# Run marking of a four-layer graph network moved beside other stages, and its lane loads placed in earlier ones

### Which function is being tuned?

```python
def segment_softmax(logits, seg, num_segments):
    m = jax.ops.segment_max(logits, seg, num_segments=num_segments)
    m = jnp.where(jnp.isfinite(m), m, 0.0)
    e = jnp.exp(logits - m[seg])
    s = jax.ops.segment_sum(e, seg, num_segments=num_segments)
    return e / s[seg]
...
h = jnp.maximum(_layernorm(x, axis=-1), 0.0)
x = x + _L0_gnn_ref(h, edge_index, ...)                 # mean over neighbours, twice
h = jnp.maximum(_layernorm(x, axis=-1), 0.0)
x = x + _L1_gnn_ref(h, edge_index, edge_attr_32, ...)   # attention, softmax by source
h = jnp.maximum(_layernorm(x, axis=-1), 0.0)
x = x + _L2_gnn_ref(h, edge_index, ...)                 # normalised sum
h = jnp.maximum(_layernorm(x, axis=-1), 0.0)
x = x + _L3_gnn_ref(h, edge_index, edge_attr_2, ...)    # attention, softmax by destination
```

### What does the change do?

`mark_runs` becomes a class `RunMarks`, whose parts run inside other stages. The instructions of the marks stay what they were.

- Destination: each of the four lane loads is issued by the SyncE queue within the source sort, at octets 16, 48, 80 and 112 of 131. The matmuls are put ahead of octet 16 of the third sum, the VectorE work beside that sum, and the row stores are issued at its octet 65.
- Source: the four lane loads are issued at the head of `start1`, and the marking is a stage of its own after `tables1`, which also stores the table (`store1` is gone).
- The buffer `tall` is narrower (128 columns in place of 196) in the first layer.

```diff
-def mark_runs(nc, name, k, r, record, width):
+class RunMarks:
+    def __init__(self, nc, k, r, record, lanes, loaded):
...
+    def load_part(self, sp, q):
+        part_of = slice(q * (CA // 4), (q + 1) * (CA // 4))
+        with self.nc.allow_non_contiguous_dma(reason="one word of each record"):
+            sp.dma_start(self.lanes[:, part_of], self.every[:, part_of]).then_inc(self.loaded, 16)
...
+    def sp(self, sp):
+        r = self.r
+        sp.wait_ge(self.rows_made, 4)
...
+            sp.dma_start(by_block(r.lane_rows[chunks, :]), self.turned16[0:n, low:high, :]).then_inc(self.stored, 16)
+            for h in range(r.heads):
+                sp.dma_start(by_block(r.far_rows[chunks, h * (P + 1):(h + 1) * (P + 1)]), self.far[0:n, low:high, :]).then_inc(self.stored, 16)
...
+    def pe(self, pe):
...
+        pe.wait_ge(self.loaded, 64)
+        nc.tensor.matmul(self.heads_ps[:, 0:CA], k.top_row[:], lanes[:], start=True, stop=True).then_inc(self.spread, 1)
...
+    def dve(self, dve):
...
+def mark_runs(nc, name, marks, stores):
...
         @block.sync
         def _(sp):
-            with nc.allow_non_contiguous_dma(reason="one word of each record"):
-                for q in range(4):
-                    part_of = slice(q * quarter, (q + 1) * quarter)
-                    sp.dma_start(lanes[:, part_of], every[:, part_of]).then_inc(loaded, 16)
...
+            for out, in_ in stores:
+                sp.dma_start(out, in_).then_inc(rows_stored, 16)
+            marks.sp(sp)
+            sp.wait_ge(rows_stored, 16 * len(stores))
+            marks.sp_end(sp)
...
@@ def sort_and_sum
                 held.sp(sp, o)
+                if o % (OCTETS // 4) == OCTETS // 8:
+                    marks.load_part(sp, o // (OCTETS // 4))
...
             terms.sp_end(sp)
+            sp.wait_ge(marks.loaded, 64)
...
@@ def sum_blocks
+        marks.buffers(at)
...
             for o in range(OCTETS):
                 held.sp(sp, o)
+                if o == OCTETS // 2:
+                    marks.sp(sp)
+            marks.sp_end(sp)
...
             for o in range(OCTETS):
+                if o == OCTETS // 8:
+                    marks.pe(pe)
                 held.pe(pe, pairs, parts, acc, o, into)
+
+        @block.vector
+        def _(dve):
+            marks.dve(dve)
...
@@ def node_stage
         @block.sync
         def _(sp):
+            if before:
+                before(sp)
             sp.wait_ge(finished, 1)
...
@@ def build
+        marks = [RunMarks(nc, k, r, record, sb(f"run_lanes_{n}", [P, CA]), nc.alloc_semaphore(f"run_lanes_{n}_in"))
+                 for r, record, n in zip(rows, (by_dst, by_src), ("dst", "src"))]
...
-        mark_runs(nc, "mark_dst", k, into, by_dst, 4)
-        mark_runs(nc, "mark_src", k, outof, by_src, 34)
...
-        node_stage(nc, "start1", k, start1, roots=1)
+
+        def load_lanes(sp):
+            for q in range(4):
+                marks[1].load_part(sp, q)
+        node_stage(nc, "start1", k, start1, roots=1, before=load_lanes)
         linear(nc, "tables1", k, wide, c.tables1, 196, c.tables1_bias, tall)
         keys_values = dram("keys_values", (NP, P))
-        node_stage(nc, "store1", k, lambda o: None, [(by_tile(keys_values), tall[:, :, 0:P])])
+        mark_runs(nc, "mark_src", marks[1], [(by_tile(keys_values), tall[:, :, 0:P])])
...
-            sum_blocks(nc, "gcn_sum", k, pairs, parts, acc, blocks[SRC], SRC)
+            sum_blocks(nc, "gcn_sum", k, pairs, parts, acc, blocks[SRC], SRC, marks[0])
```

More of the change, by code:

```diff
@@ L901, in _, with buffers, sp_end @@
                 step(v.tensor_tensor(pairs.firsts[:, c, 0:BLOCKS].rearrange("p (d s) -> p d s", d=NT), sums, whole, ALU.subtract))
-def mark_runs(nc, name, k, r, record, width):
+class RunMarks:
+    def __init__(self, nc, k, r, record, lanes, loaded):
+        self.nc, self.k, self.r, self.lanes, self.loaded = nc, k, r, lanes, loaded
+        self.every = record.rearrange("(p c) w -> p c w", p=P)[:, :, 1].bitcast(F32)
+        self.blocks = [(0, 3, P), (3, 4, CA - 3 * P)]
+    def load_part(self, sp, q):
+        part_of = slice(q * (CA // 4), (q + 1) * (CA // 4))
+        with self.nc.allow_non_contiguous_dma(reason="one word of each record"):
+            sp.dma_start(self.lanes[:, part_of], self.every[:, part_of]).then_inc(self.loaded, 16)
+    def buffers(self, at):
+        self.same, self.lone, self.part = at.sb("same", [P, CA]), at.sb("lone", [P, CA]), at.sb("part", [P, CA])
+        self.heads_ps, self.ends_ps, self.tiles_ps = at.ps("heads_ps", [P, 512]), at.ps("ends_ps", [P, 512]), at.ps("tiles_ps", [P, 512])
+        self.node_ps, self.turn_ps = self.tiles_ps[:, CA:CA + 4], at.ps("turn_ps", [P, 4, P])
+        self.turned, self.turned16, self.far = at.sb("turned", [P, 4, P]), at.sb("turned16", [P, 4, P], BF16), at.sb("far", [P, 4, P + 1])
+        self.spread, self.stepped, self.cleared = at.sem("spread"), at.sem("stepped"), at.sem("cleared")
+        self.lanes_turned, self.rows_made, self.stored = at.sem("lanes_turned"), at.sem("rows_made"), at.sem("stored")
+    def sp(self, sp):
+        r = self.r
+        sp.wait_ge(self.rows_made, 4)
+        for low, high, n in self.blocks:
+            chunks = slice(low * P, low * P + (high - low) * n)
+            by_block = lambda ap: ap.rearrange("(q c) f -> c q f", c=n)
+            sp.dma_start(by_block(r.lane_rows[chunks, :]), self.turned16[0:n, low:high, :]).then_inc(self.stored, 16)
+            for h in range(r.heads):
+                sp.dma_start(by_block(r.far_rows[chunks, h * (P + 1):(h + 1) * (P + 1)]), self.far[0:n, low:high, :]).then_inc(self.stored, 16)
+    def sp_end(self, sp):
+        sp.wait_ge(self.stored, 2 * 16 * (1 + self.r.heads))
+    def pe(self, pe):
+        nc, k, r, lanes = self.nc, self.k, self.r, self.lanes
+        nc.tensor.matmul(self.tiles_ps[:, 0:CA], k.steps[0:NT, 0:1].to_broadcast([NT, P]), r.past[:], start=True, stop=True).then_inc(self.spread, 1)
+        pe.wait_ge(self.loaded, 64)
+        nc.tensor.matmul(self.heads_ps[:, 0:CA], k.top_row[:], lanes[:], start=True, stop=True).then_inc(self.spread, 1)
+        nc.tensor.matmul(self.ends_ps[:, 0:CA], k.end_row[:], lanes[:], start=True, stop=True).then_inc(self.spread, 1)
+        for c in range(0, CA, P):
+            n = min(P, CA - c)
+            nc.tensor.matmul(self.node_ps[0:n, c // P:c // P + 1], lanes[:, c:c + n], k.top_row[:, 0:1], start=True, stop=False)
+            last = nc.tensor.matmul(self.node_ps[0:n, c // P:c // P + 1], r.past[:, c:c + n], k.steps[0:NT, 3:4], start=False, stop=True)
+        last.then_inc(self.spread, 1)
+        for c in range(0, CA, P):
+            n = min(P, CA - c)
+            last = nc.tensor.transpose(self.turn_ps[0:n, c // P, :], lanes[:, c:c + n], k.ident[:])
+        last.then_inc(self.lanes_turned, 1)
+    def dve(self, dve):
+        step = Steps(dve, self.stepped)
+        v = self.nc.vector
+        self.nc.vector.memset(self.r.link[:], 0.0).then_inc(self.cleared, 1)
+        self.nc.vector.memset(self.r.node[:], 0.0).then_inc(self.cleared, 1)
+        self.nc.vector.memset(self.far[:], FAR).then_inc(self.cleared, 1)
+        dve.wait_ge(self.spread, 4)
+        dve.wait_ge(self.cleared, 3)
+        heads, ends, tiles = self.heads_ps[:, 0:CA], self.ends_ps[:, 0:CA], self.tiles_ps[:, 0:CA]
+        step(v.tensor_copy(self.r.node[:, 0:3], self.node_ps[:, 0:3]))
+        step(v.tensor_copy(self.r.node[0:CA - 3 * P, 3:4], self.node_ps[0:CA - 3 * P, 3:4]))
+        step(v.tensor_copy(self.same[:], ends))
+        step(v.tensor_tensor(self.r.link[:, 1:CA], self.same[:, 0:CA - 1], heads[:, 1:CA], ALU.is_equal))
+        step(v.tensor_tensor(self.lone[:], self.same[:], heads, ALU.is_equal))
+        step(v.tensor_copy(self.part[:], tiles))
+        step(v.tensor_tensor(self.part[:, 0:CA - 1], self.part[:, 0:CA - 1], tiles[:, 1:CA], ALU.is_equal))
+        step(v.tensor_tensor(self.r.link[:, 1:CA], self.r.link[:, 1:CA], self.part[:, 0:CA - 1], ALU.mult))
+        step(v.tensor_scalar(self.part[:], heads, NONE, None, ALU.is_lt))
+        step(v.tensor_tensor(self.r.link[:, 0:CA], self.r.link[:, 0:CA], self.part[:], ALU.mult))
+        here, after = self.r.link[:, 0:CA], self.r.link[:, 1:CA + 1]
+        step(v.tensor_tensor(self.lone[:], self.lone[:], here, ALU.mult))
+        step(v.tensor_tensor(self.part[:], self.lanes[:], heads, ALU.is_equal))
+        step(v.tensor_tensor(self.r.ends[:, :, 0], self.part[:], here, ALU.mult))
+        step(v.tensor_tensor(self.part[:], self.lanes[:], self.same[:], ALU.is_equal))
+        step(v.tensor_tensor(self.part[:], self.part[:], after, ALU.mult))
+        step(v.tensor_tensor(self.same[:], self.part[:], self.r.ends[:, :, 0], ALU.mult))
+        step(v.tensor_tensor(self.r.ends[:, :, 1], self.part[:], self.same[:], ALU.subtract))
+        step(v.tensor_tensor(self.part[:], self.r.ends[:, :, 0], self.r.ends[:, :, 1], ALU.add))
```

(61 more changed lines are left out.)

### Where does the old version spend its time?

One profiled execution on the slowest core, in us unless ns is written; L12 is line 12 of the kernel. 1 busy time (PEld: TensorE's weight loads), 2 busy tenths in 40 slices (PEclk: granted clock), 3 DMA queues, 4 the chain that ended last, 5 costly groups with the idle time before them and its releaser, 6 DMA issues. The chain is left out here.

```text
span 4261.2 us, 97154 instructions
## 1 busy us (share of the span) xinstructions
PE 2874.1 (67%) x33372; PEld 2394.9 (56%) x33373; DVE 2373.3 (56%) x5708; ACT 812.3 (19%) x2097; POOL 2186.0 (51%) x2408
## 2 busy tenths in 40 slices
PE   4666664777777749999951466666459964666663
PEld 3545552666666638888841355555447753555553
DVE  7777776666666635555523466666420025666664
ACT  1222221333333321112110111111100011111111
POOL 1777771555555616767640377777000005777770
PEclk6555555666666665555555555555555555555555
DMA  2422211444444415655676244444024403333340
GB/s 69 138 75 70 67 52 47 141 141 141 141 141 140 137 56 156 167 162 164 171 75 17 71 100 100 100 100 96 5 60 121 119 25 92 96 98 95 98 90 9
DMA packets 452992, 419.99 MB, mean 99 GB/s; under 512 B 267719, under 2 KB 313420, under 8 KB 452704
## 3 DMA queue, kind: packets, MB, share of 16 engines
q1 hardware_dynamic: 374922, 339.92, 30.0%
q0 software_dynamic: 68096, 66.33, 7.5%
q10 hardware_dynamic: 9686, 9.60, 0.7%
HBM read 309.26 MB, written 106.34 MB: 98 GB/s over the span
## 5 line engine op out<-in xcount | busy, mean ns | idle before, releaser
L1575 POOL DMA_INDIRECT attend_pass_rows<-mix_values,attend_pass_rec x440 | 445.8, 1013 | 142.8 <-issue 140.8
L1575 POOL DMA_INDIRECT attend_pass_rows<-keys_values,attend_pass_rec x440 | 446.4, 1015 | 130.7 <-issue 125.6
L686 POOL DMA_INDIRECT by_dst<-dst_edges_rec,dst_edges_slot x416 | 429.6, 1033 | 140.1 <-issue 139.2
L686 POOL DMA_INDIRECT by_src<-src_edges_rec,src_edges_slot x416 | 403.7, 970 | 137.1 <-issue 136.5
L686 POOL DMA_INDIRECT by_pair<-pair_edges_rec,pair_edges_slot x416 | 400.7, 963 | 133.1 <-issue 133.1
L1566 POOL MEMSET attend_pass_gate<- 128x2 f32 x2 | 0.2, 99 | 731.7 <-POOLq L111 731.7
L1590 PE MATMUL attend_pass_bank<-attend_queries,attend_pass_turned 128*128 x2640 | 348.7, 234 | 7.4 <-issue 5.2
L1590 PEld LDWEIGHTS attend_pass_bank<-attend_queries,attend_pass_turned 128*128 128x128 bf16 x2640 | 274.5, 104 | 70.3 <-issue 9.5
L1596 PE MATMUL attend_pass_bank<-all_ident,attend_pass_logits 128*32 128x128 f32 (+1 forms) x110 | 42.5, 387 | 381.7 <-DVE attend_pass_logits L1838 201.2
L1172 DVE TENSOR_TENSOR sort_dst_hot<-all_firsts,all_lane_quads 128x1024 bf16<-128x1024 bf16 x157 | 109.0, 695 | 286.8 <-PE sort_dst_made_src L1132 286.8
L1117 ACT CAST sort_dst_held_dst<-sort_dst_made_dst 128x512 bf16<-128x512 f32 x261 | 152.7, 585 | 504.6 <-PE sort_dst_made_dst L1132 504.6
(11 more groups left out here) (641 smaller groups left out, 7270.2 us busy)
## 6 DMA issues: line engine op xcount, KB each, us to landing
blocks_into_dst<-sort_dst_held_dst SPq DMA_DIRECT2D x130, 256.0 KB, 2.1
blocks_into_src<-sort_dst_held_src SPq DMA_DIRECT2D x130, 256.0 KB
sort_src_held<-blocks_into_dst SPq DMA_DIRECT2D x130, 256.0 KB
gcn_sum_held<-blocks_into_src SPq DMA_DIRECT2D x130, 256.0 KB, 2.8
sort_pairs_key_rows<-pair_edges_key_rows SPq DMA_DIRECT2D x52, 512.0 KB
sort_dst_key_rows<-dst_edges_key_rows SPq DMA_DIRECT2D x52, 512.0 KB
sort_src_key_rows<-src_edges_key_rows SPq DMA_DIRECT2D x52, 512.0 KB
edge_terms<-sort_src_terms SPq DMA_DIRECT2D x110, 128.0 KB
```

What stands on the lines that cost most here:

```text
L686: nc.gpsimd.indirect_dma_start(out=out, out_offset=bass.IndirectOffsetOnAxis(ap=e.place[:, c:c + 1], axis=0), in_=e.rec[:, c, :], in_offse ...
L1575: nc.gpsimd.indirect_dma_start(out=w.rows[b][:, u, :], out_offset=None, in_=table, in_offset=bass.IndirectOffsetOnAxis(ap=rec[b][:, u, 0:1 ...
```

### How long did it take before?

| what | value |
|---|---|
| time, median of 3 runs | 4261.19 us (4260.78 to 4265.11) |
| the profiled execution, its own time | 4263.2 us |
| its span in the profile | 4261.2 us |
| granted TensorE clock, mean | 0.552 of full speed |
| PE / DVE / POOL / ACT busy, share of the span | 67% / 56% / 51% / 19% |
| third sum, matmuls L1051 and L1047 | 3147.8 to 3439.2 us |
| its matmuls L1047: busy, idle before them | 173.9 us, 19.6 us |
| source sort with the second sum, its matmuls | 1603.8 to 2193.8 us |

### What happened to the run time?

New time over old: 0.988, so faster.

| | before | changed |
|---|---|---|
| time, median | 4260.98 us | 4210.8 us (4205.74 to 4213.29) |
| ratio to before | | 0.988, interval 0.9862 to 0.9897 |
| span of the profiled execution | 4261.2 us | 4206.9 us |
| source sort: first to last matmul of the second sum | 1603.8 to 2193.8: 590.0 us | 1604.3 to 2226.8: 622.5 us |
| from the scaling behind that sum to the first query cast of layer two | 2204.15 to 2385.67: 181.5 us | 2237.16 to 2319.76: 82.6 us |

The change made the kernel 50 us faster, 1.2%. The three stretches account for the spans of the profiled executions: -98.9 + 32.5 + 10.2 = -56.2 us, where the spans differ by -54.3 us. The medians differ by 50.2 us.

A forecast was written before the change was run, and what follows sets the result against it. The prediction took the kernel there to be bound by barrier-separated stages, none keeping an engine busy. Its terms, -63.9 + 9.5 - 32.9 - 8.1 + 10 + 12 = -73.4 us, gave 4188 us, between 4168 and 4206 us.

The forecast's parts named there:

- the destination marking leaves this place: Between source sort and layer two: the destination marking stage, 2206.6 to 2270.5 us, leaves the path, -63.9 us.
- the source marking loses its wait for the lane words: Between source sort and layer two: source marking, 67.0 us, keeps its work but not its wait, -32.9 us.
- the table store no longer has a stage of its own: Before layer two: the source marking takes in the table store, whose own stage took 8.1 us, -8.1 us.
- the norm stage ends later: Norm stage: four lane loads keep the issuing queue 24.2 us, vector work lasts 14.2 us, so about +10 us.
- The destination marks' matmuls lengthen the third sum: Third sum, held by TensorE: the marks' matmuls, 2241.3 to 2248.0 us, and some 3 us of others add about +9.5 us.
- The four loads of the destination lane words, issued within the source sort, delay it: Source sort: loads alone near 8.7 us each, four octets held ahead, a third let through; an estimate, +12 us.
- The strongest way to the other side: Each destination load stalls the sort 25 us, the third sum loses 50 us: about 4304 us; chance of slower 0.02.

### Why was the prediction wrong in one term and right in the rest?

The time fell, as forecast, but to 4210.8 us and not to 4188 us; it lies above the range of 4168 to 4206 us. The sum of six terms, one by one:

- **Between the source sort and layer two: the destination marking leaves this place (-63.9), the source marking loses its wait for the lane words (-32.9), the table store no longer has a stage of its own (-8.1), and the norm stage ends later, since it issues the lane loads of the source marks (+10): -94.9 us together.** Measured, from the scaling behind the second sum to the first query cast: 181.5 us before, 82.6 us after, -98.9 us. Right but for 4 us. The +10 is in the trace: the wait ahead of the first row of the table product grew from 8.09 to 18.27 us, since the four source lane loads hold the SyncE queue for 24.5 us and the vector work of the norm lasts 14. The other 4 us were no part of the forecast; they were gained where TensorE ran at a higher clock: the first result of the table product to the last took 15.7 us before and 13.6 us after, and the marks' matmuls ahead of VectorE's work took 6.3 us (2287.9 to 2294.2) where the forecast had 8.5 (1.8 + 6.7). TensorE had stood idle for 41 us ahead of the product before, and for 38 us after. The granted clock was then 0.50 in the first 11 us before and 0.60 in the first 12 us after, and 0.95 and 1.00 in the last 13 us; the stretch with the marks' matmuls had 0.50 before (destination marks) and 0.78 after. Full speed is 2.4 GHz, half of it 1.2 GHz. Why the rise came one group of matmuls earlier is not shown.
- **The destination marks' matmuls lengthen the third sum, +9.5 us.** Measured: 291.4 us before, 301.6 us after, +10.2 us. Right. TensorE runs the marks' matmuls from 3117.7 to 3126.8 us, 9.1 us in which the sum stands still; VectorE's part and the row stores beside the sum cost no more than the 1.1 us that are left: octet loads landed in 2.7 us (median) against 2.8 us before.

```profile
3117.65 1.51 PE L941 MATMUL gcn_sum_tiles_ps<-all_past_dst,all_steps 25*128 25x440 f32 x2
...
3125.65 1.12 PE L952 MATMUL gcn_sum_turn_ps<-all_ident,all_run_lanes_dst 128*128 128x128 f32 x4
```

- **The four loads of the destination lane words, issued within the source sort, delay it, +12 us.** Measured: 590.0 us before, 622.5 us after, +32.5 us. This is the step that failed: the term was too small by 20.5 us, of a miss of 23 us in all. The 4 us gained unforeseen made the miss smaller; against them stand 0.7 us in the third sum, 1.9 us outside the three stretches, and nearly 4 us by which the medians fell less than the spans of the profiled executions.

The failed step reasoned that a lane load (a quarter of the records' lane words, four bytes each) takes the queue for about 8.7 us, that four octets are loaded ahead, and that a third of the delay would get through. The first number was near: the next issue was held up for 9.6 to 10.1 us. The third had no measurement behind it, and the slack was read from the wrong stream. The octet loads are four deep and were not what ended TensorE's new waits. The prediction named the lane and key rows of the sort as users of the same SyncE queue but gave them no wait, and it left out the term store. All of these are two deep, and the lane rows are used at once: before the change VectorE already waited for them 42 times in the 52 groups of the sort, 42.5 us in all. With a transfer of 14080 four-byte pieces (128 partitions by 110 chunks) in the queue the next issue took 10 us; at the first of the four places ScalarE waited 6.8 us for its term store and VectorE 10.7 us for its lane rows. TensorE, which before was busy in 97% of the stage, waited 31.5 us for VectorE (9.4 before) and 12.8 us for ScalarE (0.5 before) over the stage, and the stage lost about 8 us for each load. So nearly the whole transfer got through, four times 8.1 us, and not a third of it.

What was late is the issue, and not the data behind it. At the four places the lane rows were used by VectorE 4.7, 5.0, 5.2 and 4.3 us after their issue had ended, and before the change this took 4.4 us (median of the groups in which VectorE waited for them). So at most 1 us of VectorE's wait comes from data that travel behind the lane words, and the rest from the ten microseconds at the next issue. ScalarE went on 2.2 us after the held-up issue of its term store had ended, at the first place.

That this is the queue, and not the DMA traffic as such, was shown by three runs. With the same four loads issued from ScalarE's queue the sort took 595.2 us and the kernel 4184.3 us. With the loads left on SyncE's queue but cut into forty pieces the sort took 590.5 us and the kernel 4179.1 us. With the four whole loads moved straight behind the key-row loads, the sort took 607.6 us and the kernel 4195.9 us; TensorE's waits for VectorE were 11.2 us there, those for ScalarE 15.8 us. The pieces and bytes were the same in all of them; the sum with this term set to zero, 4261.2 - 85.4 = 4176 us, is what the run in forty pieces came near to.

The strongest way to the other side, that each of the four loads stalls the sort for 25 us and that the third sum loses 50 us, did not come: the sort lost 8.1 us for each load, and the third sum 10.2 us. Its total of 4304 us was also added up 12 us too low, since it took the 12 us of this term off a sum that no longer held them; it gives about 4316 us.

The Trainium skill, "DMA: Bandwidth & Descriptors", section "Queues, rings and completion order", says that SyncE and ScalarE each have a queue row of their own on the same 16 engines, and that each engine serves the rows that have work in turn, a packet at a time. The run on ScalarE's queue agrees: interleaved with the sort's transfers, the same loads cost at most 5.2 us in place of 32.5 us.

**The main cause of the measured outcome**: the destination marking (63.9 us, of which 32.9 us of waiting for its lane words) and the source marking's like wait for its lane words left the path, and the table store went into the marking stage. That place became 98.9 us shorter, the longer norm stage and the 4 us from the clock counted in. A third of it, 32.5 us, was given back in the source sort, where each long transfer of four-byte pieces held up the next issue of the queue that feeds the sort by 10 us, and 10.2 us in the third sum, for the marks' matmuls.

What stays open is what sets the length of the hold-up. Where the next issue came at once, it ended 10.1 to 10.7 us after the issue of the lane load began; where it came some 4 us later, with a key-row load just ahead of the lane load, 13.0 to 13.7 us. No run parted these two differences.

### What carries over to other kernels?

A load hidden under a busy stage is free only if nothing that the stage needs soon stands behind it in the same queue: take the slack from the shallowest stream of that queue, not from the deepest. A transfer of many tiny pieces can hold up the next issue of its queue for most of its length (here 9.6 to 10.1 us of the 11.5 to 12.1 us until it landed), though its own issue looks free; cut it into pieces shorter than that slack, or issue it from a queue that is idle. And loads issued inside a short stage lengthen it by what their issues take beyond the stage's own work (here 24.5 us of issues beside 14 us of work).

### What did the runs show of the hardware that was not expected?

- A transfer of 14080 four-byte pieces is issued in 0.44 us, but the next issue on that queue lasts about 10 us, though it is a single store or load that else takes about 0.4 us to issue (9.61, 10.04, 9.99 and 10.10 us; 8.3 to 9.0 us when it came some 4 us later). After a transfer of 1408 pieces it took 0.7 us (median of forty).
- The 56320 four-byte pieces, moved beside the sort's own traffic from another queue, cost the sort no more than 5.2 us, though they took 34.7 us in the kernel before, where they ran alone, from the first issue to the first matmul that used them.
